# Local attention on TensorE in smaller pieces, in another order and other banks, with GpSimd making the lower weight parts

**Profiler page.** The page is one execution under the profiler, slowest core; times in us unless marked ns, Lnnn a source line. Parts: engine busy times, 40 slices in busy tenths (PEclk is TensorE's granted clock), DMA queues, the critical chain, the costliest instruction groups (busy, mean ns, idle before and its releaser), DMA issues. The chain is left out here.

```text
span 1180.8 us, 27532 instructions; the slowest of 8 cores (1160.0 to 1180.8 us)
## 1 busy us (share of the span) xinstructions
PE 934.5 (79%) x11457; PEld 747.6 (63%) x11457; DVE 802.3 (68%) x1639; ACT 608.9 (52%) x1376; POOL 594.2 (50%) x644
## 2 busy tenths in 40 slices
PE   6897668999888888887996699679878866867643
PEld 4675456878777777776776556556756645546532
DVE  3665566887688678776782454568834687588766
ACT  2542356777677667766675166358853511221131
POOL 2342276676677676766672045367721424476000
PEclk8898777888899889989997799869988987979875
DMA  7000011021211212122101300001024000000000
GB/s 248 2 1 1 1 49 56 20 69 38 87 38 54 72 37 85 41 72 58 30 24 60 121 25 1 1 14 25 19 79 176 1 0 1 1 1 1 1 0 9
DMA packets 12765, 47.79 MB, mean 40 GB/s; under 512 B 1696, under 2 KB 2720, under 8 KB 11744
## 3 DMA queue, kind: packets, MB, share of 16 engines
q1 hardware_dynamic: 12640, 46.02, 12.4%
HBM read 32.12 MB, written 0.26 MB: 27 GB/s over the span
## 5 line engine op out<-in xcount | busy, mean ns | idle before, releaser
L800 POOL TENSOR_TENSOR l0ffn_rotated<-l0ffn_rotated,l0ffn_r 128x1024 f32<-128x1024 f32 x48 | 113.7, 2369 | 54.1 <-DVE l0ffn_r L979 54.1
L1099 PE MATMUL ps<-l0ffn_wqkv_upper,l0ffn_hT 128*128 128x512 f32 x288 | 105.2, 449 | 20.8 <-DVE l0ffn_r L979 10.8
L806 POOL TENSOR_TENSOR l0ffn_rotated<-l0ffn_rotated,l0ffn_rn 128x1024 f32<-128x1024 f32 x48 | 106.1, 2210 | 3.3
L888 ACT ACTIVATE l0ffn_pr<-ps,l0ffn_negmax 128x64 f32<-128x64 f32 x384 | 81.0, 361 | 40.7 <-DVE l0ffn_negmax L1000 40.7
L1099 PEld LDWEIGHTS ps<-l0ffn_wqkv_upper,l0ffn_hT 128*128 128x128 f32 x288 | 54.6, 210 | 31.8 <-DVE l0ffn_r L979 11.7
L1124 PE MATMUL ps<-l0ffn_kT,l0ffn_qT 64*32 64x64 f32 x3072 | 43.2, 238 | 35.1 <-issue 35.1
L1159 PE MATMUL ps<-weights,l0ffn_aoT 128*128 128x128 f32 x384 | 62.4, 328 | 6.3 <-ACT l0ffn_aoT L899 4.8
L1124 PEld LDWEIGHTS ps<-l0ffn_kT,l0ffn_qT 64*32 64x32 f32 x3072 | 35.5, 111 | 49.5 <-issue 49.4
L311 PE MATMUL ps<-ones,ident 128*128 128x128 f32 x288 | 46.7, 339 | 24.6 <-DVE bn_st L258 24.6
L1159 PEld LDWEIGHTS ps<-weights,l0ffn_aoT 128*128 128x128 f32 x384 | 57.0, 235 | 9.5 <-issue 6.2
L971 DVE TENSOR_TENSOR l0ffn_rotated<-ps,l0ffn_tables_scaled 128x1024 f32<-128x1024 f32 x48 | 58.4, 1218 | 6.3 <-ACT l0ffn_squares L872 5.3
(11 more groups left out here) (478 smaller groups left out, 2820.2 us busy)
## 6 DMA issues: line engine op xcount, KB each, us to landing
l0ffn_values_shifted<-l0ffn_values SPq DMA_DIRECT2D x24, 384.0 KB, 3.5
weights<-in_l0ffn_mlp SPq DMA_DIRECT2D x6, 537.0 KB, 7.1
weights<-in_l0ffn_q SPq DMA_DIRECT2D x6, 512.0 KB, 5.2
weights<-in_l0ffn_k SPq DMA_DIRECT2D x6, 512.0 KB, 5.3
weights<-in_l0ffn_v SPq DMA_DIRECT2D x6, 512.0 KB, 5.2
weights<-in_l0ffn_out SPq DMA_DIRECT2D x6, 512.0 KB, 6.5
l0ffn_values_shifted<-l0ffn_values SPq DMA_DIRECT2D x18, 128.0 KB, 3.6
weights<-in_l2ffn SPq DMA_DIRECT2D x1, 2288.0 KB, 9.4
```

Of the source, the lines that this page charges most:

```text
L800: nc.gpsimd.tensor_tensor(rq[:, i % 2, x], rq[:, i % 2, x], r2[:, x], ALU.add).then_inc(*G(i, "rot", x))
L806: nc.gpsimd.tensor_tensor(v, v, rn[:, i % 2, x].unsqueeze(2).to_broadcast([P, H, E]), ALU.mult).then_inc(*G(i, "unit", x))
L888: last = nc.scalar.activation(pr[:, g * SPAN:(g + 1) * SPAN], s[:, g * SPAN:(g + 1) * SPAN], ACT.Exp, bias=nm[:, i % 2, g:g + 1])
L1099: last = nc.tensor.matmul(C.bank((Q, K, VALUES)[x] + hf), hT[:, part, at:at + P], w[:, col:col + 512], start=(k == 0), stop=(k == 2))
```

**Starting point.**

| | us |
|---|---|
| median of 3 runs | 1178.58 |
| lowest, highest | 1174.35, 1193.57 |
| the profiled execution | 1182.58 |
| its span on the slowest core (core 2) | 1180.8 |
| spans of the eight cores | 1160.0 to 1180.8 |

**Task.**

```
qkv = x @ Wqkv
q = l2norm(q) * qs;  k = l2norm(k) * ksc
q = q * cos * scale + rotate_half(q) * sin * scale
k = k * cos / scale + rotate_half(k) * sin / scale
sim = q @ k.T over the own and the previous window, masked
out = softmax(sim) @ v
x = x + out @ Wo
h = shift_token(x);  h = layernorm(h)
a, g = split(h @ W1 + b1)
x = x + (a * gelu(g)) @ W2 + b2
```

**Change tried.** It does five things in `local_layers`, for both stages.

1. The lists of calls in the four loops are in another order. Keeping the output, mixing the heads, the add, the shift and the normalisation of an item move from iteration item+2 to item+3, where its MLP already was.
2. `scores` is split into the masks and four pieces, `weigh_values` into four pieces, `project` into its halves (in l1ffn there is one half, and the second call does nothing), with other steps between the pieces.
3. The banks are numbered anew, and waits are changed to suit.
4. GpSimd makes the lower weight parts of all layers but the first of each stage (`later_lower_part`); VectorE keeps only the first layer's.
5. The q, k and v weights of a layer are asked for two items earlier, those of out and mlp also two items earlier, and the value shift waits for the value products of two items before.

The diff, cut:

```diff
-    for _t, _k in enumerate("qkv"):
-        LOADS["l0ffn"][NT * (_l - 1) + _t] = ((f"l0ffn_{_k}_{_l}", f"l0ffn_split_{_k}_{_l - 1}"),)
+    for _t, _k in zip((-2, -1, 0), "qkv"):
+        LOADS["l0ffn"].setdefault(NT * (_l - 1) + _t if NT * (_l - 1) + _t >= 0 else "first", []).append(
+            (f"l0ffn_{_k}_{_l}", f"l0ffn_split_{_k}_{_l - 1}"))
-    LOADS["l0ffn"][NT * (_l - 1) + 3] = tuple((f"l0ffn_{_k}_{_l}", f"l0ffn_{_l - 2}") for _k in ("out", "mlp"))
+    LOADS["l0ffn"][NT * (_l - 1) + 1] = tuple((f"l0ffn_{_k}_{_l}", f"l0ffn_{_l - 2}") for _k in ("out", "mlp"))
...
-    Q, K, VALUES, QT, KT, SCORES, PT, O = 6, 0, 0, 6, 2, 2, 4, 4
-    YT, MIX, SHIFTED, HNT, GATE_UP, DOWN = 5, 5, 7, 4, 2, 6
+    Q, K, VALUES, QT, KT, SCORES, PT, O = 6, 2, 6, 2, 4, 4, 6, 0
+    YT, MIX, SHIFTED, HNT, GATE_UP, DOWN = 5, 1, 0, 0, 0, 7
...
             sp.wait_ge(*V.at(i, "values"))
+            if i >= 2:
+                sp.wait_ge(*PE.at(i - 2, "O"))
...
+        def later_lower_part(l, x):
+            eng.wait_ge(*A.at(l, "upper", x))
+            nc.gpsimd.tensor_tensor(lower[:, l % 2, thirds(x)], layers[l][LAYER_PACKS[x]],
+                                    upper[:, l % 2, thirds(x)].bitcast(F32), ALU.subtract).then_inc(*G(l, "split", x))
```

204 lines of the change are left out of this document (106 added, 98 removed).

**Effect.** Faster: a run takes 3.9% less time than it did.

The changed kernel took 1132.4 us, median of four runs (1132.2 to 1133.8), beside 1180.7 us for the kernel before (four runs, 1174.4 to 1193.6). The ratio is 0.961, 95% interval 0.957 to 0.966: faster by 3.9%, where 3.4% and 1138 us were forecast. Not all of it is less work or waiting: in the two profiled executions the eight cores took 1167.9 us on the mean before and 1129.6 after, 38.3 less, while the slowest core gained 48.8. The other 10 us come from the spread among the cores, 1160.0 to 1180.8 before and 1127.3 to 1132.0 after.

A forecast was written before the change was run, and what follows sets the result against it. Instruction-supply gaps, lowered clock and VectorE's weight part were taken to hold back l0ffn: 466 to 418 us (-48), then +2, +1 and +4 for ends and l1ffn, -41: 1141.6 profiled, 1138 in the median; range 1114 to 1172.

The forecast's parts named there:

- The full item, 17.5 + 0.4 = 17.9: One l0ffn item at full clock: 17.5 us for the new loop with hand-overs, plus 0.4 us of remaining gaps.
- TensorE's 16.2 and GpSimd's 16.1 fit under 17.5: Per l0ffn item, the loads of TensorE and GpSimd in us were claimed to stay below the 17.5 us loop.
- The stops are a supply in blocks of 256: TensorE's waits before the l0ffn scores, 35.1 us in 21 spells, were taken as instructions arriving in blocks of 256.
- Seven items kept at 0.81, 19.2 us each: Seven l0ffn items were assumed to stay at the 0.81 granted clock, bound by TensorE, at 19.2 us each.
- I count nothing for it: Asking for q, k, v weights two items earlier removes ScalarE's 13.4 us of k waits; no separate gain was counted.
- The weight part: Moved to GpSimd in 15 l0ffn and 3 l1ffn items: VectorE 16.8 to 14.0 us an item, GpSimd's pass 2.37.
- Ends, +2 and +4: After the last exponents, l0ffn's end was to take 2 us more net and l1ffn's end 4 us more.
- l1ffn items +1: Items of l1ffn were to go from 13.1 to 13.4 us without weight parts, +1 us over the stage.
- The better case: No gaps and little 0.81 clock in l0ffn: 33 + 21 x 17.4 = 398, near 1114 us; chance 0.08.
- 3 us more than the busiest engine asks for: In the kernel before, a full l0ffn item was said to cost 3 us above its busiest engine's load.
- The stops didn't stay: Rival: instruction gaps in l0ffn stay for most of 1.5 us, items of 19.0, 1156 us; chance 0.14.
- no chain broke the clock: Rival: waits in the one-iteration chain lower TensorE's clock, l0ffn items of 22.3 us, 1221 us; chance 0.10.

The follow-up runs named there:

- experiment 3: The kernel before with ten more matmuls ahead of the l0ffn stage, nothing else changed; 1182.5 us, one run.
- experiment 2: The changed kernel with TensorE's small products adjacent again (all 128 score matmuls together, all 128 value products together); 1157.3 us, ratio 0.982.
- experiment 8: The kernel before with the lower weight part on GpSimd and the weight loads asked for earlier, order, pieces and banks as before; 1142.3 us, ratio 0.965.
- experiment 11: The changed kernel with l1ffn in the old order and, in l0ffn, the last value products before the second value-projection half and the split before the row sums; ratio 0.963.
- experiment 7: The changed kernel with the last quarter of value products before the second value-projection half, and the input's split before the row sums; ratio 0.966 to the kernel before.

**Why the prediction was right, and where it was not.**

- *The full item, 17.5 + 0.4 = 17.9.* Measured 17.9, with and without a weight part. The composition differs, so the number is in part luck. The chain through ScalarE and VectorE was sized well: it has 0.50 us to spare in 17.9. But the stops are 0, not 0.4, and "TensorE's 16.2 and GpSimd's 16.1 fit under 17.5" is the term that failed: TensorE's work came to 17.35, and with 0.56 us of standing that is the item. The forecast took TensorE's load from the old order and gave the pieces no price.
- *The stops are a supply in blocks of 256.* Shown by experiment 3 and by the transfers that land before each stop ends; that spreading removes them, by experiment 2. Their price, 1.5 us an item, was about right for the kernel before (31 us over the 23 steps). What the forecast lacked is the price of the cure, 1.0 us of TensorE's time an item, so that with the part and the loads done, order, pieces and banks together bring 9 us (experiment 8 against the changed kernel).
- *Seven items kept at 0.81, 19.2 us each.* This term was mis-sized, and it is most of the error in the stage: no item of the profiled run was at 0.81, which is 7 x 1.3 = 9.1 of the 10.9 us by which 418 missed 407.1. The shorter first four steps gave most of the rest. The second profile of before shows that the stretch belonged to one execution. Here too luck had a part: 466.4 us was the slowest core's stage with that stretch in it (454.6 is the mean of both profiles), the forecast kept the stretch on both sides, and the spread among the cores, worth 10 of the 48 us, was no term of it.
- *Loads: "I count nothing for it".* Here the step failed. They are worth 18 us alone, and taking them from the changed kernel costs 41: the new loop of 17.9 exists only if no q, k or v load is waited for.
- *The weight part.* GpSimd's pass takes 2.38 (2.37 taken), its scaling is 1.90 always. Its worth in the new order is 17.6 us, in the old one 35.
- *Ends, +2 and +4; l1ffn items +1; -41 in all.* On core 2 the stretch between the two stages' splits grew by 4.2 and l1ffn by 4.0 (its seven steps gained 1.2, its end lost 5.2); another 2.2 stand ahead of the stage. The terms measured are -59.3 + 2.2 + 4.2 + 4.0, -48.8 with what rounding and the rest of the kernel add. On the mean of the cores the ends cost more, 4.3 and 7.6 us, where 2 and 5 were forecast: both were sized too low.
- *Two sums.* The better case is 33 + 21 x 17.4 = 398, 68 less than 466; with its own +7 and from 1178.6 that is 1118, not 1114. And "3 us more than the busiest engine asks for" is 20.6 less the 17.8 us that the shortest item lasts; its busiest engine asks for 16.2.
- *The rivals.* The stops didn't stay, no chain broke the clock (1.00 in every full item), and the waits for the finished item don't show among the rows. In the traces 0.81 came to single pairs of cores in single executions (the first profile of before, experiment 11). The Trainium skill ("TensorE: Matmul & The Clock Gate", Seeing it yourself) expects a die as a whole at 13/16; the level agrees, but in the two traces that show it it held two cores of a die and not the other two. In single runs without a trace all four cores of a die had clocks that low together (0.77 to 0.82 in one of 1224 us of experiment 7).

**What to carry to other kernels.**

Before crediting a reordering, do its small companions alone: here an earlier load table and one pass on another engine give 0.965 without it, and the order and that pass without the loads give nothing (1.002). Where over a hundred small matmuls with their weight loads pass in 1.5 to 2 us, look for idle time of TensorE without a releaser and for positions that step evenly; larger matmuls between the pieces remove it. Count what the pieces cost the engine itself, though: here 19 of the 23 us of stops came back as TensorE's own time. Keep large transfers away from such stretches: in these traces the stops were twice as long beside them. And when the metric is the slowest of eight cores, a wait whose length differs from core to core costs more than its mean.
